# Reordering ScalarE and VectorE work inside the units of a gated attention and ternary FFN block

## The diff under test

Four things change. In each unit, VectorE takes `make_h` of the previous unit's quadrant 21 first, ahead of `low_h` of 11; ScalarE takes the SiLU of 21, the copy and `high_h` of 21 ahead of `high_h` of 11. In units without down tiles `add_22` follows `low_h` of 21 at once, and `low_h` and `high_h` of 12 come late in the unit. Of the ternary work, the rounding and the sign pass of a down block go to two different units, both after `high_h` of 12, the up and gate blocks are done one unit at a time, and VectorE's share of the down block is spread over n = 0, 1 and 2. The terms for n = 8 and the `shift` of batch 0 are put elsewhere in units 6 to 8: of the evictions of n = 7, all four now come before the low halves of T1, B22 and T2. One transpose and its copy go behind the first product.

```diff
--- before.py
+++ after.py
@@ -131,7 +131,7 @@
 
         A11, A12, A21, A22, S1, S2, S4, S3 = range(8)
         T_ORDER = ("B11", "B21", "B22", "T3", "T1", "T2", "T4")
-        T_ORDER_B = ("B11", "B21", "T1", "T2", "B22", "T3", "T4")
+        T_ORDER_B = ("B11", "B21", "T1", "B22", "T2", "T3", "T4")
         T_BLK = {"B11": 0, "B21": 1, "B22": 2, "T1": 3, "T2": 4, "T3": 5, "T4": 6}
         HSLOT = {"11": 0, "12": 1, "21": 2, "22": 3}
         LAST_D = NN - 4
@@ -502,7 +502,7 @@
                     if last:
                         if i == 1:
                             total(2 * NABS, 3 * NABS, 3 * NABS, ps_pt)
-                        if i > 0:
+                        if 0 < i < 3:
                             transpose_x(b * NT + i - 2)
                     else:
                         if i == 0:
@@ -613,6 +613,7 @@
                     expand(ps_c[(n - 1) % 2][:, (i % 2) * 512:(i % 2 + 1) * 512], (2 * q, 2 * q + 1), h, i, True, True)
 
             product1(0)
+            transpose_x(NG - 3)
             product2(0)
             product5(0)
             transpose_x(NG - 2)
@@ -750,7 +751,8 @@
                         copy_at(b + 1, NT - 2)
                         norm_p(b + 1, NT - 1)
                     if last:
-                        copy_x(b * NT + i - 2)
+                        if i < 3:
+                            copy_x(b * NT + i - 2)
                     elif i == 0:
                         exp_row(b + 1, 0)
                         exp_row(b + 1, 1)
@@ -848,18 +850,22 @@
 
             def shift(b, i):
 
-                act.wait_ge(s_ev, 4 * (b + 4 if b < 2 else b + 6) + i + 1)
+                act.wait_ge(s_ev, 4 * {0: 2, 1: 5, 2: 8, 3: 9}[b] + i + 1)
                 act.activation(y_tile(b, i), y_tile(b, i), ACT.Identity, bias=km1[:, b * NT + i:b * NT + i + 1])\
                     .then_inc(s_shift, 1)
 
-            def ternary_down(c):
+            def round_down(c):
 
                 act.wait_ge(d_dw, 16 * (c + 1))
-                act.wait_ge(d_spill, 16 * 8)
-                act.wait_ge(s_thr, 2)
+                act.wait_ge(s_inv, 2)
                 act.activation(xt_flat[:, :], xt_flat[:, :], ACT.Identity, bias=magic, scale=inv[:, 2:3])\
                     .then_inc(s_dround, 1)
+
+            def sign_down(c):
+
                 act.wait_ge(s_dround, c)
+                act.wait_ge(d_spill, 16 * 8)
+                act.wait_ge(s_x2n, NG)
                 act.activation(t_d[:, c * ACOLS:(c + 1) * ACOLS], xt_flat[:, :], ACT.Sign, bias=nmagic).then_inc(s_tda, 1)
 
             def high_b(n, blk, src):
@@ -868,62 +874,71 @@
                 high_t(blk, src)
 
             copy_1(0)
+            copy_x(NG - 3)
             copy_5(0)
+            sign_unit(3)
             silu(0, "11")
             copy_x(NG - 2)
             for n in range(NN):
-                high_h(n, "11")
+                down = n >= 3
                 if n > 0:
                     silu(n - 1, "21")
                 copy_u2(n)
                 if n > 0:
                     high_h(n - 1, "21")
+                high_h(n, "11")
                 if n == 0:
                     copy_x(NG - 1)
                 silu(n, "12")
-                if n == 0:
-                    sign_unit(3)
-                if n == 2:
+
+                if n == 3:
                     round_unit(4)
-                if n == 3:
                     sign_unit(4)
+                if n == 4:
                     round_unit(5)
                     sign_unit(5)
-                if n == 4:
-                    ternary_down(1)
+                if n == 5:
                     round_unit(6)
-                if n == 5:
                     sign_unit(6)
+                if n == 6:
                     round_unit(7)
                     sign_unit(7)
-                if n in (6, 7):
-                    ternary_down(n - 4)
-                if n in (8, 9, 12, 13):
-                    for i in range(NT):
-                        shift({8: 0, 9: 1, 12: 2, 13: 3}[n], i)
                 if n == 7:
+                    high_b(n, "B21", xf_half(2, 1))
                     act.wait_ge(s_t1, 2)
                     high_b(n, "T1", xf_half(3, 0))
+                    high_b(n, "B22", xf_half(3, 1))
                     act.wait_ge(s_t2, 2)
                     high_b(n, "T2", xf_half(2, 0))
-                    high_b(n, "B22", xf_half(3, 1))
                 if n == 8:
                     act.wait_ge(s_t3, 2)
                     high_b(n, "T3", t3_sb)
                     act.wait_ge(s_t4, 2)
                     high_b(n, "T4", xf_half(2, 1))
-                high_h(n, "12")
+                if n in (9, 12, 13):
+                    for i in range(NT):
+                        shift({9: 1, 12: 2, 13: 3}[n], i)
+
+                if down:
+                    high_h(n, "12")
+                if n in (3, 5, 7):
+                    round_down((n - 1) // 2)
+                if n in (4, 6, 8):
+                    sign_down(n // 2 - 1)
                 silu(n, "22")
                 if n + 1 < NN:
                     copy_1(n + 1)
+                if not down:
+                    high_h(n, "12")
                 high_h(n, "22")
+                if n == 6:
+                    act.wait_ge(s_xf, NG)
+                    high_b(n, "B11", xf_half(2, 0))
+                    for i in range(NT):
+                        shift(0, i)
                 if n + 1 < NN:
                     silu(n + 1, "11")
                     copy_5(n + 1)
-                if n == 6:
-                    act.wait_ge(s_xf, NG)
-                    high_b(n, "B11", xf_half(2, 0))
-                    high_b(n, "B21", xf_half(2, 1))
             silu(NN - 1, "21")
             high_h(NN - 1, "21")
 
@@ -1038,11 +1053,10 @@
                         row_rsum(b + 1, i + 1)
                     if b == 1:
                         if i == 2:
+                            weight_scale(0, 2, ps_q, 0)
                             low_t(0, "B11", xf_half(0, 0))
                         if i == 3:
                             low_t(0, "B21", xf_half(0, 1))
-                    if b == 1 and i == 3:
-                        weight_scale(0, 2, ps_q, 0)
                     if b == 2:
                         if i == 0:
                             unit_ternary(0, 1)
@@ -1117,7 +1131,9 @@
                     hold(dve, s_coef, 2)
                 if 32 <= k < 40 and i == 0:
                     hold(dve, d_re[b % 2], 16)
-                if 24 <= k < 32:
+                if 16 <= k < 20:
+                    hold(dve, s_shift, k - 16 + 1)
+                if 28 <= k < 32:
                     hold(dve, s_shift, k - 24 + 1)
                 if 40 <= k < 48:
                     hold(dve, s_shift, k - 40 + 9)
@@ -1129,45 +1145,51 @@
                 evict(4 * (n - 3) + i, ps_c[(n - 1) % 2][:, (i % 2) * 512:(i % 2 + 1) * 512], h if q < 4 else 2 + h, i)
 
             add_11(0)
-            make_h(0, "11")
             for n in range(NN):
                 down = 3 <= n < NN - 1
-                low_h(n, "11")
                 if n > 0:
                     make_h(n - 1, "21")
+                make_h(n, "11")
+                add_12(n)
+                if n > 0:
                     low_h(n - 1, "21")
-                add_12(n)
-                if down:
+                if not down:
+                    add_22(n)
+                else:
                     evict_half(n, 0)
-                if n in (1, 2):
-                    ternary_down(2 * n - 2)
+                low_h(n, "11")
                 make_h(n, "12")
                 if down:
                     evict_half(n, 1)
                     if n == 7:
-                        low_t(NU, "T1", xf_half(3, 0))
-                        low_t(NU, "T2", xf_half(2, 0))
+                        low_t(NU, "B21", xf_half(2, 1))
                     if n == 8:
                         low_t(NU, "T3", t3_sb)
                     evict_half(n, 2)
+                    evict_half(n, 3)
+                    low_h(n, "12")
+                    if n == 7:
+                        low_t(NU, "T1", xf_half(3, 0))
+                    if n == 8:
+                        low_t(NU, "T4", xf_half(2, 1))
+                    add_22(n)
                     if n == 7:
                         low_t(NU, "B22", xf_half(3, 1))
-                    if n == 8:
-                        low_t(NU, "T4", xf_half(2, 1))
-                    evict_half(n, 3)
-                low_h(n, "12")
-                add_22(n)
                 make_h(n, "22")
                 if n + 1 < NN:
                     add_11(n + 1)
+                if not down:
+                    low_h(n, "12")
+                if n == 7:
+                    low_t(NU, "T2", xf_half(2, 0))
                 low_h(n, "22")
-                if n in (1, 2):
-                    ternary_down(2 * n - 1)
-                if n + 1 < NN:
-                    make_h(n + 1, "11")
                 if n == 6:
```

(6 more changed lines are left out.)

## The computation

```python
def ternary_quant(w):
    scale = jnp.mean(jnp.abs(w)) + 1e-8
    q = jnp.clip(jnp.round(w / scale), -1.0, 1.0) * scale
    return w + jax.lax.stop_gradient(q - w)

def xattn(t, ctx):                      # t = layernorm(x)
    query = jnp.einsum('bnc,dc->bnd', ctx, Wq) + bq
    key = jnp.einsum('bnc,dc->bnd', ctx, Wk) + bk
    attention = jax.nn.softmax(jnp.einsum('bnd,bmd->bnm', query, key), axis=-1)
    return jnp.einsum('bln,bmn->blm', t, attention)

def ffn(x):
    wu, wg, wd = map(ternary_quant, (W_up, W_gate, W_down))
    hidden = _silu(jnp.einsum('bsd,ed->bse', x, wu)) * jnp.einsum('bsd,ed->bse', x, wg)
    return jnp.einsum('bse,de->bsd', hidden, wd)

x = x + jnp.tanh(g_xattn[0]) * xattn(_layernorm(x), ctx)
x = x + jnp.tanh(g_ffn[0]) * ffn(_layernorm(x))
```

## Where the time went without the edit

| what | value |
|---|---|
| median of 3 executions | 455.97 us (455.43 to 456.16) |
| profiled execution | 455.74 us, span 453.8 us |
| TensorE (PE) busy | 416.7 us, 92% |
| VectorE (DVE) busy | 285.8 us, 63% |
| ScalarE (ACT) busy | 258.1 us, 57% |
| GpSimd (POOL) busy | 100.3 us, 22% |
| mean granted TensorE clock | 0.985 of full speed |
| share of the chain that ended last | PE 53%, ACT 15%, DVE 14%, issue 12%, POOL 6% |

### Its profile

One profiled execution on the slowest core, in us unless ns is written; L12 is line 12 of the kernel. 1 busy time (PEld: TensorE's weight loads), 2 busy tenths in 40 slices (PEclk: granted clock), 3 DMA queues, 4 the chain that ended last, 5 costly groups with the idle time before them and its releaser, 6 DMA issues.

```text
span 453.8 us, 5469 instructions
## 1 busy us (share of the span) xinstructions
PE 416.7 (92%) x1748; PEld 190.7 (42%) x1748; DVE 285.8 (63%) x402; ACT 258.1 (57%) x345; POOL 100.3 (22%) x151
## 2 busy tenths in 40 slices
PE   7999969899688889999979769999999999999897
PEld 5445434444333333444424224344444444444343
DVE  0574682988757776667576864766666666665422
ACT  2877986785466567667745565564452656426300
POOL 0233250788781002500940500000000000000000
PEclk9999999999999999999989898999999999999999
DMA  8998822061300002020002000004130000000013
GB/s 277 414 420 313 313 57 106 1 254 47 140 0 2 1 0 94 0 94 0 1 1 92 0 1 1 1 0 163 71 139 1 0 1 1 1 0 2 0 69 117
DMA packets 12267, 36.26 MB, mean 80 GB/s; under 512 B 1360, under 2 KB 1360, under 8 KB 10192
## 3 DMA queue, kind: packets, MB, share of 16 engines
q1 hardware_dynamic: 12240, 35.92, 21.5%
HBM read 29.62 MB, written 6.29 MB: 79 GB/s over the span
## 4 chain that ended last, share of the span: by engine, by line
PE 53%; ACT 15%; DVE 14%; issue 12%; POOL 6%; DVEq 0%; POOLq 0%; ACTq 0%
PE pair L599 19%; PE pair L528 11%; PE pair L530 11%; PE pair L455 5%; PE pair L425 3%; ACT sh L827 2%; DVE xf L1090 2%; DVE xf L1080 2%; DVE sh L1095 2%; ACT w_sb L704 2%; PE pair L434 2%; DVE xf L1085 2%; ACT xf L821 2%; ACT w_sb L710 1%; ACT xf L841 1%
## 5 line engine op out<-in xcount | busy, mean ns | idle before, releaser
L528 PE MATMUL pair<-xb_hi,w_sb 128*128 128x512 f16 x448 | 171.0, 382 | 15.0 <-issue 3.4
L530 PE MATMUL pair<-xb_lo,w_sb 128*128 128x512 f16 x448 | 170.8, 381 | 0.0
L599 PE MATMUL pair<-x_sb,sh 128*128 128x512 bf16 x512 | 116.2, 387 | 7.2 <-DVE c L1090 7.2
L821 ACT ACTIVATE xf<-xf,small 128x512 f32<-128x512 f32 x48 | 34.7, 722 | 94.8 <-DVE xf L1085 47.0
L599 PEld LDWEIGHTS pair<-x_sb,sh 128*128 128x128 f16 x512 | 50.6, 99 | 71.2 <-DVE c L1090 9.2
L528 PEld LDWEIGHTS pair<-xb_hi,w_sb 128*128 128x128 bf16 x448 | 44.0, 98 | 73.6 <-issue 7.0
L1124 DVE SCALAR_TENSOR_TENSOR x_sb<-pair,small,x_sb 128x512 f32<-128x512 f32 x56 | 42.0, 749 | 38.7 <-PE pair L599 37.7
L530 PEld LDWEIGHTS pair<-xb_lo,w_sb 128*128 128x128 bf16 x448 | 44.0, 98 | 51.3 <-issue 1.2
L455 PE MATMUL pair<-sh,xt_sb 128*128 128x512 f32 x128 | 57.5, 593 | 0.1
L1095 DVE TENSOR_TENSOR sh<-xf,sh 128x512 f16<-128x512 f32 x48 | 38.7, 807 | 23.8 <-ACT sh L827 23.7
L1090 DVE SCALAR_TENSOR_TENSOR xf<-xf,small 128x512 f32<-128x512 f32 x48 | 38.4, 801 | 20.2 <-ACT xf L821 20.0
(11 more groups left out here) (91 smaller groups left out, 443.7 us busy)
## 6 DMA issues: line engine op xcount, KB each, us to landing
w_sb<-in_wugT SPq DMA_DIRECT2D x8, 1024.0 KB, 8.5
xt_sb<-in_xT SPq DMA_DIRECT2D x16, 256.0 KB, 3.9
x_sb<-in_x SPq DMA_DIRECT2D x4, 1024.0 KB, 7.9
xf<-in_wdT SPq DMA_DIRECT2D x4, 1024.0 KB, 6.2
xt_sb<-in_wdT SPq DMA_DIRECT2D x4, 1024.0 KB, 4.7
out<-x_sb SPq DMA_DIRECT2D x16, 256.0 KB, 2.0
sh<-in_ctxT SPq DMA_DIRECT2D x4, 512.0 KB, 3.9
x_dram<-x_sb SPq DMA_DIRECT2D x8, 256.0 KB, 3.2
```

Source lines behind the costliest of these rows:

```text
L528: pe.matmul(dst[:, m * 512:(m + 1) * 512], w[:, o:o + P], hi[:, k * 512:(k + 1) * 512], start=start and k == 0, stop=False, skip_group_che ...
L530: last = pe.matmul(dst[:, m * 512:(m + 1) * 512], w[:, o:o + P], lo[:, k * 512:(k + 1) * 512], start=False, stop=k == 1, skip_group_check= ...
L599: ins = pe.matmul(dst, h_part(n, c, lo)[:, i * P:(i + 1) * P], t_d[:, e * DM:(e + 1) * DM], start=first and n == units[0] and r == 0 and l ...
L821: act.activation(cb(n, c)[:, 0:512], src, ACT.Silu, scale=su[:, :]).then_inc(s_silu[c], 1)
```

## Expected

TensorE was taken as nearly the limit, its waits in units 0 to 8 winnable: 6.5 + 3.4 + 4.5 + 2.5 - 1.5 = 15.4 us, from 455.97 to about 440.5 us, range 435.5 to 449 us.

## Measured

Faster: a run takes 6.4% less time than it did.

The kernel after takes 426.55 us (median of four, 426.31 to 427.05) against 455.82 us before: a ratio of 0.936, 95% interval 0.9343 to 0.9376, or 29.3 us less. The forecast was 440.5 us, with 435.5 to 449 us as its range. The profiled execution took 426.31 us, its span is 424.3 us, with a mean granted clock of 0.996 (before 0.985).

A forecast was written before the change was run, and what follows sets the result against it.

The forecast's parts named there:

- the attention: Stage before the units: stays as it is, its handover limited by VectorE; no gain counted.
- units 0 to 2: Units 0 to 2: an earlier `add_22` frees ScalarE's copies sooner, about 2.5 us gained.
- the last unit: End of the kernel: stays as it is, nothing idle from 300 us on; no gain counted.
- The waits ahead of the down tiles: Start of the down tiles: of 7.2 us waiting for `make_h` of 21, about 6.5 us goes with 21 first.
- The first product of unit 8 behind unit 7's last eviction: Product 1 of unit 8: the 3.42 us "issue" wait at 267.65 goes as evictions come first, 3.4 us.
- The clock: Behind the stalls for down tiles and unit 8's product: lost clock returns, 5.4 us estimated, 4.5 us counted.
- new costs: Sign pass before the first SiLU, shifts before unit 7's `copy_5`, later float32 work in unit 6: may cost 1.5 us.
- The handover to the units: From attention to the units: limited by VectorE, stays as it is; no gain counted.

The follow-up runs named there:

- both old orders: Kernel after, with quadrant 21 behind 11 and `add_22` and the halves of 12 late again in units 0 to 2: 433.79 us.

## Afterwards

### Why the prediction was wrong

It named the mechanism in units 6 to 8 rightly and sized it well, but it forecast 15.4 us of a gain that was 29.3 us, because it left out or mis-sized three other places: the attention (5.2 us, put at nothing), units 0 to 2 (8.5 us, put at 2.5) and the last unit (1.9 us, put at nothing).

**The main cause of the 29 us** is that quadrant 21 of the previous unit now comes first on ScalarE and VectorE. This alone, put into the kernel before, took 456.3 us to 443.7 us (by the interval 10 to 14 us less): 12.6 us, the largest single part and less than half. In the kernel before, TensorE waited 7.2 us in three waits for that `make_h`, and after the two long ones 32 down matmuls took 8.77 us instead of 6.91. The remaining gain has four more sources: the weight scale computed one tile earlier (about 5 us), the early `add_22` in units 0 to 2 together with 21 first (5.7 us on top of the 2.8 us that 21 first alone brought there, of which unit 3 gives 1.6 us back, 19.0 us instead of 17.4), the evictions of unit 7 ahead of the low halves, with the rest of the moved work of units 6 to 8 (3.9 us on top of 21 first, from 63.4 to 59.4 us for the three units), and some 1.8 us at the end.

**The waits ahead of the down tiles: right.** It expected 6.5 of the 7.2 us that TensorE waited for `make_h` of 21 to go; none is left after, and 0.2 us with 21 first alone. It put the long wait of unit 6 down to VectorE work beside GpSimd's float32 pass. The runs bear this out with a condition: a `make_h` of 128x512 with both tensors in SBUF took 2.83 us beside such a pass, against 0.75 us alone; beside GpSimd's bfloat16 passes it took up to 1.6 us. With 21 put behind 11 again in units 3 to 14 of the kernel after, where that pass comes a unit later, unit 6 lost nothing and unit 7 lost 3.4 us. The Trainium skill, SBUF — State Buffer, section "Who interferes with whom", says that a VectorE instruction with two SBUF inputs contends with a GpSimd instruction that reads SBUF, and one with at most one SBUF input, outside the two-port modes, does not. The traces agree: `make_h` of 21, which reads its gate from PSUM, took 0.75 us at 224.28 us of the kernel with 21 first alone, while a float32 pass of GpSimd ran (222.48 to 225.28 us). One `make_h` with both tensors in SBUF, in the kernel with 21 behind 11 again, was not slowed: it started 0.2 us ahead of such a pass and took 0.74 us.

**The first product of unit 8 behind unit 7's last eviction: right.** The prediction expected this wait of 3.42 us to go, and it is gone. With the down block's passes on ScalarE ahead of the high halves again and T1's low half on VectorE ahead of the last two evictions, 2.7 us came back and the kernel took 429.7 instead of 426.6 us; which of the two does it was not tried.

**The clock: right in kind, 4.5 us counted.** The three stretches of 15 us in units 6 to 8 that had a granted clock of 0.89 before (225 to 240, 255 to 270 and 270 to 285 us) lost about 1.65 us each, 5.0 us; after, these units have a clock of 1.00. Units 6 to 8 gained 13.0 us: the waits that went are 9.0 us (TensorE idle for 10.65 us before, 1.6 us after), the clock is 5.0 us, and the 1.0 us that this is too much is about what VectorE's cuts moved against TensorE's work there (6 matmuls, 1.3 us). The forecast for units 3 and 6 to 8, 6.5, 3.4 and 4.5 less 1.5 us, was 12.9 us, and units 3 to 8 gained 13.6. As new costs, for which 1.5 us was counted, the kernel after has waits of 0.8 us for `copy_5` and 0.6 us for an eviction in unit 7.

**Units 0 to 2: half of the cause, and the wrong size.** The prediction gave the earlier `add_22` there 2.5 us, and these units gained 8.5. It took the wait for `copy_5` alone, 3.0 us, as its measure. The list of TensorE's waits in the kernel before had `copy_u2` with 2.5, `copy_1` with 1.0 and `add_22` with 2.7 us as well, of which 1.7 us is in the last unit:

```profile
PE pair L528 <- DVE xf L1085: 2.7, 2, 1.7
PE pair L528 <- ACT xf L841: 2.5, 3, 1.2
...
PE pair L528 <- ACT xf L835: 1.0, 1, 1.0
```

More telling is the length of a unit: 56 matmuls at 0.216 us are 12.1 us, and units 0 to 2 took 13.1, 13.9 and 15.7. Here the round between ScalarE and VectorE was longer than TensorE's work, so a step that leaves the round shortens every such unit. The chain through unit 1 to 2 of the kernel before shows it, with TensorE nowhere in it (start us, us, what):

```profile
146.14 0.76 DVE xf L1090
146.92 0.64 ACT sh L827
...
148.26 1.23 DVE xf L1085
...
150.14 1.01 ACT xf L835
...
151.24 0.58 DVE xf L1075
...
154.23 0.76 DVE xf L1090
...
155.54 0.67 ACT c L821
156.21 0.91 ACT xf L841
```

`add_22` (L1085) waits for 12's two halves and 21's SiLU (c L821) for 11's high half, though neither needs them. With `add_22` alone late again these units took 37.3 us, with both old orders 42.7, as before (42.6), though the ternary passes stayed where the change put them: under the old orders their move brings nothing on balance. So taking the early `add_22` away again costs these units 3.2 us, near what the prediction gave it, and the rest of the 8.5 us needs 21 first, which it did not count in these units.

**The attention: the step that failed outright.** The prediction said that it stays as it is. The diff, though not the description of the change above it, moves the weight scale ahead of a low half and one tile earlier, and the list of waits had a line for just that, 3.7 us of TensorE for the result of L981, with the clock at 0.96 behind it. That one move put into the kernel before took 456.2 us to 450.8 us, and the wait is gone. The prediction read VectorE as the limit from the handover and did not ask what each moved line in the attention releases: TensorE's projection for batch 3 goes into the PSUM bank from which the scale is read.

**The last unit: also missed.** It was said to stay, with nothing idle from 300 us on, and the stretch behind its `add_11` fell from 42.95 to 41.03 us. Before, TensorE waited 1.7 us for `add_22` (L1085) there, at 424 us, the longer of the two in the row above. The early `add_22` acts in unit 15 too, and after the wait is gone. With 21 first alone 1.6 us of it stayed, which leaves the place of `add_22` as the likely cause; it was not tried alone there.

**The handover to the units: right.** It was said to stay, and from the last `make_x1` to the first `add_11` it is 5.03 us before and after. Two waits of 1.6 and 1.2 us became one of 2.95 us, and the stretch of 10 us around it has a mean clock of 0.83 (1.00 before).

### What to carry to other kernels

Go through the diff line by line and look up, for each moved call, who waits for its result in the list of TensorE's waits; a moved scalar computation of under 1 us held up 5 us of the kernel here. Size a reordering by the length of the repeated unit against the matmul time in it, not by one line of waits: where the unit is longer, the round between the other two engines sets it, and each step that is taken out of the round counts in every such unit. Undoing one part of a change in the new kernel tells less than doing it alone in the old one when two parts cover the same wait: 21 behind 11 cost 4.8 us in units 3 and 7 of the new kernel, while 21 first gained 10.9 us in units 3, 6 and 7 of the old one.

### What the runs showed of the hardware

TensorE's clock fell behind some waits and not behind others of nearly the same length. Half clock came with waits of 2.99, 3.17, 3.42, 3.7 and 4.0 us; in the profiled executions none followed the waits of 2.7 and 2.8 us that two kernels kept at the first product of unit 8. The length of the wait alone does not decide it: ahead of unit 0 the kernel after and the four kernels made from it all waited 2.95 us. The stretch of 110 to 120 us had a clock of 0.83 or 0.84 in four of them and 1.00 in the fifth, with 21 behind 11 in units 3 to 14, although the programs are the same up to there:

```profile
110.00:120.00 10.00, 5.12 (x25) 2.15 (x23) 7.36 (x15) 3.23 (x5) 6.88 (x12) 1.00 0.44 157
```

There the clock fell only with the next wait, of 2.0 us (0.91 from 118 to 136 us). The stretch from 257 to 272 us behind the wait of 2.84 us in the kernel with 21 first alone:

```profile
257.00:272.00 15.00, 12.16 (x58) 5.49 (x57) 9.96 (x13) 7.09 (x11) 0.00 (x0) 1.00 0.00 1
```

In the kernel before, the stretch behind the wait of 3.42 us:

```profile
270.00:285.00 15.00, 13.93 (x57) 6.01 (x58) 9.15 (x12) 6.62 (x9) 0.00 (x0) 0.89 0.00 1
```

The granted clock has two levels here, 1.2 and 2.4 GHz, and a stretch at 0.89 is part at one and part at the other. In the kernel before, behind each of the waits of 2.99 and 3.17 us for `make_h` of 21, 32 down matmuls took 1.86 us more than at full clock, so what a shortened wait gives back can be well over its own length, and the clock's share of a gain has to be read in the trace of each kernel.
